# Two attention and expert blocks on one core: statistics a step earlier, elu from h + 1, routing 2 to 3 steps closer, padding rows in a fixed place

## The chip, the cores and the metric

One Trainium2 chip, of which the kernel uses one core. The metric is the device time in microseconds (us) of one execution. A profiled execution also has a span, from the first to the last recorded event; its own time is a little longer.

## What is computed

`x` is 128 graphs of 128 nodes with 128 features, `adj` a 128x128 mask that all graphs share. Four layers follow each other, each added to its input:

```python
x = x + elu(softmax(mask(leaky(s1 + s2))) @ (ln(x) @ W0))          # 1 head
x = x + moe0(ln(x))     # top 2 of 8 experts, relu, weights: softmax of the two logits
x = x + elu(concat_h(softmax(mask(leaky(ei + ej))) @ (ln(x) @ W1[h])))   # 4 heads
x = x + moe1(ln(x))     # top 2 of 8 experts, gelu, weights: the two softmax probabilities
```

Each expert is 128 to 256 to 128. `ln` has no weights, so a constant added to a whole row changes nothing behind it.

## The kernel before

There are two blocks (`l` = 0 and 1), each with two stages.

**The attention stage** walks over 32 quads of 4 graphs (`NQ` = 32). It is a software pipeline written out by hand: every engine has a function `step(t, ...)` that names, in a fixed order, the pieces it does in step t, and each piece belongs to the quad q = t minus a lag. In order of the data: DVE's `row_stats` and `row_moments` (mean and variance), GpSimd's `deviations` (called POOL in the profile; lines L402 and L404, 1/sqrt), scaling of the rows (ACT in block 0, POOL's `scale_rows`, L411, in block 1), transposes, projection and scores on PE, `maxima`, `negated_leaky_max` and `leaky` on DVE (L940, L949, L958), `rectify` and the exponentials on ACT (L766, L774), the product with h (`mix`, L604), `weigh` on DVE (L973, writes `hp`), the elu, and the sum into `X`. In block 1 the sum is POOL's `add_elu` (L418).

Behind it comes **the routing**, on the new rows: statistics again, `transposes2` and `logits` on PE (L616, L628), `take_logits` on DVE (L1012), then for each batch of two quads (16 batches) the chains `first` (8 linked small DVE instructions), `second` (7), `weights` (4), and `place` (5), which gives each row its slot in the DRAM table `rows_by_pair`. There is a region in that table for each of the 28 pairs of experts. `ranks` on PE counts rows for `place`. POOL then scatters the batch's rows with one indirect DMA per graph (L456), 4 in a step. POOL's loop runs 11 steps past the 32 in block 0 and 13 in block 1.

**The expert stage** runs over NT = 155 tiles of 128 rows, each of one pair. When all slots are known, a chain of 22 small DVE instructions (`plan`, L1215 to L1232) makes a table of tiles. SP loads a tile's rows once every scatter has landed. The last tile of a region may run past its rows. For that, 28 DMAs of `no_row` (padding, 66.5 KB each) are written behind the rows of each region in each block, 14 from SP and 14 from ACT (`zero_ends`).

Of the kernel before, what the change touches and what calls it, by code (L numbers as in the profile page):

```python
# [52 lines left out]
def build_program(nc, x, adj, gnn_w, gnn_a, gate_w, gate_b, w1, b1, w2, b2, consts, out):  # L53
# [9 lines left out]
    MOMENTS = NQ + 5  # L63
    SPLIT_LINKS = 5
    N_CONSTS = 7 + len(gate_b) + 2 * HEADS[1]
    FIRST_LINKS, SECOND_LINKS, WEIGHT_LINKS, PLACE_LINKS, PLAN_LINKS = 8, 7, 4, 3, 21
# [4 lines left out]
    rows_dram = nc.dram_tensor("rows_by_pair", (NPAIR * CAP + P, ROW), F32).ap()  # L71
    between = nc.dram_tensor("between_blocks", (NG, P, P), F32).ap()

    with ExitStack() as ctx:  # L74
# [28 lines left out]
        def two(name, shape, dt=F32):  # L103
# [5 lines left out]
        neghalf = sb("neghalf", [P, 2 * QG])  # L109
        xn = two("xn", [P, QG, P])  # L110
# [41 lines left out]
        cst = sb("cst", [P, NE + 5 * NPAIR])  # L152
        rev2 = cst[:, 0:NE]
        pairconst, region, grow_region, grow_lower, grow_upper = (
            cst[:, NE + k * NPAIR:NE + (k + 1) * NPAIR] for k in range(5))
        ones_pair = sb("ones_pair", [P, NPAIR])
        tile_no = sb("tile_no", [P, 2])
        cnt = sb("cnt", [P, NPAIR])
# [4 lines left out]
        shift = sb("shift", [P, NPAIR])  # L163
        le = sb("le", [P, 2, NPAIR])
        lx = sb("lx", [P, 2, NPAIR])
        tvals = sb("tvals", [P, 2, 3])
        tstart = sb("tstart", [P, 2])
        tvalid = sb("tvalid", [P, 2])
        base_i = sb("base_i", [P, NPAIR], I32)
# [31 lines left out]
        rinv_done, hp_done, mn_done, ex_done = sem("rinv_done"), sem("hp_done"), sem("mn_done"), sem("ex_done")  # L201
        pos_added, elu_done, resid_done = sem("pos_added"), sem("elu_done"), sem("resid_done")
# [5 lines left out]
        padded, absorbed = sem("padded"), sem("absorbed")  # L208
# [79 lines left out]
        def zero_ends(eng, pairs):  # L288
            for c in pairs:
                end = eng.value_load(base_i[0:1, c:c + 1], min_val=0, max_val=NPAIR * CAP - P)  # L290
                eng.dma_start(rows_dram[bass.ds(end, P), :], no_row[:, :]).then_inc(padded, 16)

        @block.sync
        def _(sp):
# [5 lines left out]
                     (cst[:, :], consts.partition_broadcast(P))]  # L300
# [20 lines left out]
            for l in range(2):  # L321
# [21 lines left out]
                sp.wait_ge(plan, l * PLAN_LINKS + 1)  # L343
                zero_ends(sp, range(0, NPAIR, 2))
# [979 lines left out]
```

## Time and profile before

| | |
|---|---|
| time, median of 3 runs | 1497.46 us (1493.42 to 1498.78) |
| profiled execution, its own time | 1496.5 us |
| its span | 1494.7 us |
| PE, DVE, ACT, POOL busy | 84%, 81%, 70%, 58% |
| mean granted TensorE clock | 0.919 of full speed |

The attention stage of block 0 and its routing lie from about 13 to 348 us, its experts from 352 to 660; attention of block 1 lies from about 680 to 1184, its experts from 1188 to the end. The shares are averages over these four stages, and each has its own limit. `<-` in a row names what released an engine that sat idle. "issue" is idle time for which the profile shows no releaser.

### The profile page before, as it was taken

Reading aid. Unit: us, or ns where it says so; the run is one execution under the profiler, and the core shown is the slowest. Engines: PE = TensorE matmul, PEld = TensorE weight load, DVE = VectorE, ACT = ScalarE, POOL = GpSimd, SP = SyncE. Lnnn points to the kernel's source line nnn. Section 1 sums busy time; section 2 is a strip of 40 time slices with the busy share of each in tenths; the row PEclk is TensorE's granted clock in tenths of the full one; section 3 lists DMA queues with packets and bytes.
Section 4 is the critical chain, followed back from the end, with each engine's and each line's share of the span. In section 5 each row is a group of like instructions: output and inputs, shape, how many; then the busy total and the mean of one; then the engine's idle time right before and its main releaser. Section 6 shows DMA issues by size and latency. Waiting matters only on the chain. (4 is left out here: it accounts for less than half of the span.)

```text
span 1494.7 us, 38546 instructions
## 1 busy us (share of the span) xinstructions
PE 1251.3 (84%) x10397; PEld 1168.4 (78%) x10450; DVE 1217.1 (81%) x4789; ACT 1040.4 (70%) x3702; POOL 859.9 (58%) x1034
## 2 busy tenths in 40 slices
PE   5888888722999999978999898888883199999998
PEld 4677677612999999976788788878872199999997
DVE  3788888844999999974778999999966199999997
ACT  4877777601666666655999999999971066666665
POOL 2247777767555555543344777777756355555554
PEclk9999999755999999996999999999975599999999
DMA  7401010151222222228000000000002322222221
GB/s 202 105 14 32 32 36 31 37 90 37 71 67 68 74 66 72 64 53 245 28 1 2 23 22 20 22 24 23 22 25 60 72 61 63 71 71 68 69 72 36
DMA packets 118592, 84.09 MB, mean 56 GB/s; under 512 B 23575, under 2 KB 109867, under 8 KB 118384
## 3 DMA queue, kind: packets, MB, share of 16 engines
q1 hardware_dynamic: 96240, 45.45, 12.4%
q0 software_dynamic: 18112, 34.27, 7.2%
q10 hardware_dynamic: 4032, 1.91, 0.9%
q8 instruction: 92, 1.51, 0.4%
q14 instruction: 116, 0.95, 0.2%
HBM read 43.44 MB, written 41.63 MB: 57 GB/s over the span
## 5 line engine op out<-in xcount | busy, mean ns | idle before, releaser
L868 ACT ACTIVATE hh<-bank,wst 128x128 f32<-128x128 f32 x1240 | 353.7, 368 | 186.1 <-PE bank L706 186.1
L706 PE MATMUL bank<-xsT,wst 128*128 128x128 f32 x2480 | 331.9, 277 | 0.0
L718 PE MATMUL bank<-experts,hh 128*128 x2480 | 328.9, 275 | 1.1 <-ACT hh L868 1.1
L456 POOL DMA_INDIRECT rows_by_pair<-X,idx_rows x256 | 256.4, 1002 | 99.2 <-issue 97.0
L706 PEld LDWEIGHTS bank<-xsT,wst 128*128 128x128 f32 x2480 | 305.5, 194 | 0.0
L718 PEld LDWEIGHTS bank<-experts,hh 128*128 128x128 f32 x2480 | 303.2, 193 | 1.5 <-issue 1.5
L774 ACT ACTIVATE ps<-es,negm 128x128 f32<-128x128 f32 x640 | 249.0, 403 | 7.6 <-DVE es L958 7.6
L478 POOL DMA_INDIRECT out_dram<-yo,xs x155 | 160.6, 1036 | 145.9 <-issue 78.9
L478 POOL DMA_INDIRECT between_blocks<-yo,xs x155 | 161.8, 1044 | 139.6 <-DVE yo L1275 73.8
L604 PE MATMUL bank<-hsb,pT 128*128 128x32 f32 (+1 forms) x1280 | 177.3, 285 | 0.8 <-ACT pT L784 0.8
L1252 DVE TENSOR_SCALAR xsn<-xs 128x128 f32<-128x128 f32 x310 | 110.2, 355 | 83.2 <-DMA xs<-rows_by_pair 64.7
L604 PEld LDWEIGHTS bank<-hsb,pT 128*128 128x128 f32 x1280 | 166.5, 203 | 2.1 <-issue 1.0
L862 ACT ACTIVATE xsT<-bank 128x128 f32<-128x128 f32 x310 | 90.9, 293 | 98.4 <-PE bank L700 98.2
L1255 DVE COPY wst<-experts 128x258 f32 x620 | 156.7, 296 | 0.5
L700 PE MATMUL bank<-ident,xsn 128*128 128x128 f32 x310 | 86.3, 278 | 76.5 <-DVE xsn L1252 76.4
L402 POOL TENSOR_SCALAR mv<-mv 128x8 f32<-128x8 f32 (+1 forms) x75 | 21.7, 290 | 200.0 <-DVE mv L931 199.4
L940 DVE TENSOR_REDUCE nmx<-bank 128x4 f32<-128x512 f32 x160 | 108.2, 676 | 27.7 <-PE bank L572 13.9
L774 ACT ACTIVATION_READ_ACCUMULATOR ps<-es,negm 128x1 f32 x640 | 129.8, 203 | 0.0
L1267 DVE SCALAR_TENSOR_TENSOR ya<-bank,xs,xb 128x128 f32<-128x128 f32 x310 | 107.8, 348 | 20.5 <-PE bank L718 6.9
L958 DVE SCALAR_TENSOR_TENSOR es<-bank,rel 128x512 f32<-128x512 f32 x160 | 107.9, 674 | 19.7 <-ACT rel L766 19.3
L920 DVE BATCH_NORM_STATS2 st<-X 128x6 f32<-128x128 f32 x512 | 108.0, 277 | 12.9 <-POOL X L418 6.9
L404 POOL TENSOR_TENSOR mv<-mv,neghalf 128x8 f32<-128x8 f32 (+1 forms) x75 | 112.2, 1496 | 6.3
(153 smaller groups left out, 2497.8 us busy)
## 6 DMA issues: line engine op xcount, KB each, us to landing
xs<-rows_by_pair SPq DMA_DIRECT2D x310, 66.5 KB
X<-in_x_dram SPq DMA_DIRECT2D x32, 256.0 KB, 3.8
X<-between_blocks SPq DMA_DIRECT2D x32, 256.0 KB, 3.9
experts<-in_L_ffn_W_dram SPq DMA_DIRECT2D x32, 128.0 KB, 2.5
rows_by_pair<-X,idx_rows POOLq DMA_INDIRECT x256, 2.4
between_blocks<-yo,xs POOLq DMA_INDIRECT x155
out_dram<-yo,xs POOLq DMA_INDIRECT x155
rows_by_pair<-no_row SPq DMA_DIRECT2D x29, 66.5 KB
```

Source lines behind the costliest of these rows:

```text
L404: pool.tensor_tensor(var, var, neghalf[:, 0:(hi - lo) * QG], ALU.pow).then_inc(rstd, 1)
L456: pool.indirect_dma_start(rows_dram, bass.IndirectOffsetOnAxis(ap=idx_rows[l][:, n:n + 1], axis=0), X[:, n, :], None).then_inc(scattered, 16)
L478: pool.indirect_dma_start(result, bass.IndirectOffsetOnAxis(ap=xs[j][:, ROW - 1:ROW].bitcast(U32), axis=0), yo[j % 4][:, :], None, bounds_ ...
L604: mm = pe.matmul(O_[ph % 2][:, c], p_i, hsb[ph][:, c], start=True, stop=True)
L706: mm = pe.matmul(HH_[k][:, c * P:(c + 1) * P], wst[k][:, c // 2, (c % 2) * P:(c % 2 + 1) * P], xsT[k % 2][:, :], start=True, stop=True)
L718: mm = pe.matmul(y, hh[k % 2][:, 2 * e + c, :], w2_c.rearrange("p a d -> p (a d)"), start=(c == 0), stop=(c == 1))
L774: ins = act.activation(ps[k][:, i * P:(i + 1) * P], es[k][:, i * P:(i + 1) * P], ACT.Exp, bias=negm[ph if l == 0 else u][:, i:i + 1], accu ...
L868: ins = act.activation(hh[k % 2][:, c, :], HH_[k][:, c * P:(c + 1) * P], func, bias=wst[k][:, c // 2, HID + c % 2:HID + c % 2 + 1])
L920: ins = dve.bn_stats(st[j][:, i, g, :], graph(q, g, 0, P))
L940: dve.tensor_reduce(nmx[k][:, :], E_[k][:, :].rearrange("p (b c) -> p b c", b=4), AX_X, ALU.max, negate=True).then_inc(max_done, 1)
L1252: dve.tensor_scalar(xsn[j % 4][:, :], xs[j][:, 0:P], xs[j][:, P:P + 1], xs[j][:, P + 1:P + 2], ALU.subtract, ALU.mult).then_inc(xsn_done, 1)
L1255: copied = dve.tensor_copy(wst[j % 4][:, e, :], experts[:, bass.ds(pair[e], 1), 0:SECOND].rearrange("p a c -> p (a c)"))
```

## The change

1. **Elu.** ACT copies h + 1 out of PSUM instead of h. A row of attention weights sums to 1, so `hp` becomes h' + 1, and elu + 1 = max(min(exp(hp - 1), 1), hp). On ACT, `negated_min` and `exp_neg` (two 128x512 instructions) become one `exp_less`. On DVE in block 0, `add_positive` and `residual` become `elu` and `residual`. In block 1 `elu` keeps its shape, and POOL adds elu + 1; the 1 too much is balanced by b2 of block 0, from which DVE takes 1 once.
2. **Statistics** of the input rows are computed one step earlier (for quad t + 1), and in block 1 POOL scales the rows ahead of `deviations` instead of behind.
3. **Routing.** `ranks`, `weights` and `place` of batch b stand in step 8 + 2b of block 0 (before 10) and 10 + 2b of block 1 (before 12); POOL's scatters follow 3 steps earlier in both blocks. In block 0 PE's `transposes2` moves ahead of the scores, and `take_logits` to the head of DVE's step.
4. **Padding.** Each region starts with 128 padding rows that stay. They are written once, by one DMA of 28 x 128 rows from SP in block 0. A pair's tiles now end with its rows, and the first one may begin in the padding. The plan shrinks to 11 instructions, and `zero_ends` is gone.
5. One more small load stands ahead of the input (`of_pair`).

```diff
-    FIRST_LINKS, SECOND_LINKS, WEIGHT_LINKS, PLACE_LINKS, PLAN_LINKS = 8, 7, 4, 3, 21
+    FIRST_LINKS, SECOND_LINKS, WEIGHT_LINKS, PLACE_LINKS, PLAN_LINKS = 8, 7, 4, 4, 10
...
-        def zero_ends(eng, pairs):
-            for c in pairs:
-                end = eng.value_load(base_i[0:1, c:c + 1], min_val=0, max_val=NPAIR * CAP - P)
-                eng.dma_start(rows_dram[bass.ds(end, P), :], no_row[:, :]).then_inc(padded, 16)
...
-                    sp.dma_start(rows_dram[NPAIR * CAP:NPAIR * CAP + P], no_row[:, :]).then_inc(padded, 16)
+                    sp.dma_start(rows_dram.rearrange("(c n) d -> n c d", c=NPAIR)[0:P],
+                                 along(no_row[:, :], NPAIR)).then_inc(padded, 16)
...
-                for t in range(NQ + 11 + 2 * l):
-                    first, second = t < NQ, 0 <= t - 5 - l < NQ
+                for t in range(-1, NQ + 8 + 2 * l):
+                    first, second = t + 1 < NQ, 0 <= t - 5 - l < NQ
...
+                    if l and 0 <= t < NQ:
+                        scale_rows(t, mv[(t - 1) % RQ][:, 0, :, :])
                     if first or second:
                         deviations(l, t, 0 if first else 1, 2 if second else 1)
-                    if first and l:
-                        scale_rows(t, mv[t % RQ][:, 0, :, :])
...
-                    b, part = divmod(t - 11 - 2 * l, BQ)
+                    b, part = divmod(t - 8 - 2 * l, BQ)
...
-                        act.activation(hsb[(j - 1) % 4][:, :], H_[:, :], ACT.Copy).then_inc(h_copied, 1)
+                        act.activation(hsb[(j - 1) % 4][:, :], H_[:, :], ACT.Copy, bias=1.0).then_inc(h_copied, 1)
...
-                        act.activation(mn[j % 2][:, :], hp[j % 2][:, :], ACT.Relu, scale=-1.0).then_inc(mn_done, 1)
-
-                def exp_neg(t, j):
-                    if there(t, 4, NQ):
-                        act.wait_ge(mn_done, l * NQ + t - 3)
-                        act.activation(ex[j % 2][:, :], mn[j % 2][:, :], ACT.Exp, scale=-1.0).then_inc(ex_done, 1)
+                        act.activation(ex[j % 2][:, :], hp[j % 2][:, :], ACT.Exp,
+                                       bias=minus_one[:, :]).then_inc(ex_done, 1)
...
-                    b, exists = batch(t, 10 + l)
+                    b, exists = batch(t, 8 + 2 * l)
...
+                row_stats(-1, 0)
+                row_moments(-1)
```

On POOL, the end of block 0's attention before, from the last statistics (L402, L404) over the scatters to what builds constants for block 1:

```order
L402 TENSOR_SCALAR mv<-mv 128x4
L404 TENSOR_TENSOR mv<-mv,neghalf 128x4
L449 COPY X<-mv 128x4x2
L456 DMA rows_by_pair<-X,idx_rows 462464x133 x28
L464 MEMSET pick_i 128x2048
```

And the same place now (L398 and L400 are the statistics, L452 the scatter):

```order
L398 TENSOR_SCALAR mv<-mv 128x4
L400 TENSOR_TENSOR mv<-mv,neghalf 128x4
L445 COPY X<-mv 128x4x2
L452 DMA rows_by_pair<-X,idx_rows 462336x133 x16
L460 MEMSET pick_i 128x2048
```

The scatters behind the last statistics went from 28 to 16.

On POOL, one step of block 1's attention before:

```order
L418 TENSOR_TENSOR X<-X,mn 128x4x128
L429 CAST parts<-sums 128x4x8
L432 TENSOR_TENSOR rest<-sums,parts 128x32
L429 CAST parts<-rest 128x4x8
L432 TENSOR_TENSOR rest<-rest,parts 128x32
L429 CAST parts<-rest 128x4x8
L402 TENSOR_SCALAR mv<-mv 128x8
L404 TENSOR_TENSOR mv<-mv,neghalf 128x8
L411 TENSOR_TENSOR xn<-X,mv 128x512
L449 COPY X<-mv 128x4x2
```

The same step now (L414 is the sum into X, L407 the scaling):

```order
L414 TENSOR_TENSOR X<-X,mn 128x4x128
L425 CAST parts<-sums 128x4x8
L428 TENSOR_TENSOR rest<-sums,parts 128x32
L425 CAST parts<-rest 128x4x8
L428 TENSOR_TENSOR rest<-rest,parts 128x32
L425 CAST parts<-rest 128x4x8
L407 TENSOR_TENSOR xn<-X,mv 128x512
L398 TENSOR_SCALAR mv<-mv 128x8
L400 TENSOR_TENSOR mv<-mv,neghalf 128x8
L445 COPY X<-mv 128x4x2
```

The scaling of the rows went from behind the two statistics instructions, which wait for DVE, to ahead of them.

## Rows read from the trace of the kernel before

**Rows 1.** Stretches: length, busy PE, PEld, DVE, ACT, POOL (instructions), clock, DMA share, GB/s.
```profile
90.00:285.00 195.00, 158.91 (x1156) 139.12 (x1157) 167.75 (x811) 149.88 (x440) 140.84 (x158) 0.93 0.10 32
...
776.00:1058.00 282.00, 253.16 (x2269) 227.74 (x2305) 261.73 (x928) 272.92 (x1003) 192.37 (x276) 1.00 0.06 19
...
1188.00:1490.00 302.00, 297.40 (x2635) 296.10 (x2635) 279.37 (x1085) 203.44 (x775) 159.89 (x155) 0.99 0.24 65
```

**Rows 2.** Timeline of POOL, end of the first attention block (start, us, idle before).
```profile
306.19 1.12 POOL L456 DMA_INDIRECT rows_by_pair<-X,idx_rows  x1 [0.55 <-issue]
...
329.77 0.97 POOL L456 DMA_INDIRECT rows_by_pair<-X,idx_rows  x1 [7.12 <-issue]
...
347.45 0.95 POOL L456 DMA_INDIRECT rows_by_pair<-X,idx_rows  x1 [0.30 <-issue]
```

**Rows 3.** Timeline of DVE over the same end.
```profile
292.94 0.68 DVE L973 TENSOR_TENSOR hp<-bank,rinv 128x512 f32<-128x512 f32 x1
...
314.40 0.18 DVE L1116 TENSOR_TENSOR base<-base,bank 128x28 f32<-128x28 f32 x1
...
352.30 0.35 DVE L1252 TENSOR_SCALAR xsn<-xs 128x128 f32<-128x128 f32 x1 [30.08 <-DMA xs<-rows_by_pair]
```

**Rows 4.** Timeline of POOL, end of the second attention block.
```profile
1136.27 1.12 POOL L456 DMA_INDIRECT rows_by_pair<-X,idx_rows  x1 [0.55 <-issue]
...
1165.60 0.96 POOL L456 DMA_INDIRECT rows_by_pair<-X,idx_rows  x1 [7.97 <-issue]
...
1183.28 0.96 POOL L456 DMA_INDIRECT rows_by_pair<-X,idx_rows  x1 [0.30 <-issue]
```

**Rows 5.** Instructions on no_row (ns min/median/max, first and last start); timeline of SP queue.
```profile
L291 ACTq DMA_DIRECT2D rows_by_pair<-no_row x28: 338/339/421, 315.7 to 1164.7; - x28
...
315.79 15.03 SPq L291 DMA_DIRECT2D rows_by_pair<-no_row  x14
```

**Rows 6.** Timeline of POOL, one step of the first block.
```profile
115.26 0.19 POOL L449 COPY X<-mv 128x8 f32<-128x8 f32 x1
...
123.06 0.19 POOL L449 COPY X<-mv 128x8 f32<-128x8 f32 x1
```

**Rows 7.** Timeline of DVE, first hp of either block, last of the second.
```profile
35.45 0.68 DVE L973 TENSOR_TENSOR hp<-bank,rinv 128x512 f32<-128x512 f32 x1
...
713.53 0.68 DVE L973 TENSOR_TENSOR hp<-bank,rinv 128x512 f32<-128x512 f32 x1
...
1121.59 0.68 DVE L973 TENSOR_TENSOR hp<-bank,rinv 128x512 f32<-128x512 f32 x1
```

**Rows 8.** Waits, 180 to 240 us (total, times, longest).
```profile
DVE lg L1012 <- PE bank L628: 6.7, 5, 1.6
```

**Rows 9.** Timeline of ACT, second block, around the elu.
```profile
915.26 0.62 ACT L792 ACTIVATE mn<-hp 128x512 f32<-128x512 f32 x1
915.78 0.26 ACT L752 ACTIVATE partsT<-bank 128x128 bf16<-128x128 bf16 x1
```

**Rows 10.** Waits, 776 to 1058 us.
```profile
DVE mn L991 <- ACT ex L797: 16.7, 21, 1.9
ACT rel L766 <- DVE nmx L940: 9.1, 18, 0.7
```

**Rows 11.** Timeline of POOL and of DVE, second block.
```profile
909.87 1.20 POOL L418 TENSOR_TENSOR X<-X,mn 128x512 f32<-128x512 f32 x1
...
916.86 1.33 POOL L411 TENSOR_TENSOR xn<-X,mv 128x512 f32<-128x512 f32 x1
...
909.53 1.56 DVE L949 SCALAR_TENSOR_TENSOR negm<-nmx 128x4 f32<-128x4 f32 x1
...
917.21 1.00 DVE L949 SCALAR_TENSOR_TENSOR negm<-nmx 128x4 f32<-128x4 f32 x1
```

**Rows 12.** Groups by line on DVE.
```profile
L991 DVE SCALAR_TENSOR_TENSOR mn<-ex,hp 128x512 f32<-128x512 f32 x32 | 23.5, 735 | 31.2 <-ACT ex L797 31.2
...
L983 DVE SCALAR_TENSOR_TENSOR hp<-hp,X 128x512 f32<-128x512 f32 x32 | 21.9, 684 | 0.0
```

More of the change, by code:

```diff
@@ L653, in step @@
                         project(t, j)
+                        transposes2(t)
                         scores(t, j, 0)
                         logits(t)
-                        transposes2(t)
                     else:
-                        late = later(l, t, j, B)
                         for u in range(4):
@@ L663, in step @@
                             if u == 0:
-                                transposes2(late[0])
-                                ranks(late[0])
+                                transposes2(t)
+                                ranks(t)
                             elif u == 1:
@@ L671, in step @@
                                 turn_parts(t, j)
+                                logits(t)
                             else:
                                 scores(t, j, u)
-                                logits(late[0])
                             mix(t, j, u)
@@ L678, in _ @@
                     pe.wait_ge(consts_pool, 12)
-                attention_steps(pe, step, 9 + 2 * l)
+                attention_steps(pe, step, 7 + 2 * l)
                 pe.wait_ge(tvals_done, l + 1)
@@ L848, in step @@
                                 copy_h(t, j)
-                attention_steps(act, step, 8 + 2 * l)
+                attention_steps(act, step, 7 + 2 * l)
                 if l:
                     act.preload_act_table_set("gelu_and_others")
-                act.wait_ge(plan, l * PLAN_LINKS + 1)
-                zero_ends(act, range(1, NPAIR, 2))
                 func = ACT.Gelu if l else ACT.Relu
@@ L1016, in first @@
                 def first(t, n):
-                    b, exists = batch(t, 8 + l)
+                    b, exists = batch(t, 7 + l + (1 if l and n else 0))
                     if not exists:
@@ L1121, in step @@
                         invert_sums(t, j)
+                        take_logits(t)
                         maxima(t, j, 0)
+                        first(t, 0)
+                        weigh(t, j)
+                        first(t, 1)
+                        negated_leaky_max(t, j, 0)
+                        first(t, 2)
+                        place(t, 0)
+                        row_stats(t, 0)
+                        first(t, 3)
+                        place(t, 1)
+                        row_stats(t, 1)
@@ L1123, in step @@
+                        first(t, 4)
+                        weights(t, 0)
+                        row_moments(t)
+                        first(t, 5)
+                        place(t, 2)
+                        weights(t, 1)
+                        leaky(t, j, 0)
+                        first(t, 6)
+                        place(t, 3)
+                        weights(t, 2)
+                        first(t, 7)
+                        elu(t, j)
                         second(t, 0)
-                        weights(t, 0)
@@ L1137, in step @@
-                        leaky(t, j, 0)
-                        second(t, 4)
-                        place(t, 1)
-                        first(t, 0)
-                        add_positive(t, j)
-                        place(t, 2)
-                        first(t, 1)
-                        place(t, 3)
-                        place(t, 4)
-                        take_logits(t)
-                        first(t, 2)
-                        second(t, 5)
-                        residual(t, j)
-                        first(t, 3)
@@ L1151, in step @@
-                        second(t, 6)
-                        for n in range(4, FIRST_LINKS):
-                            first(t, n)
+                        residual(t, j)
+                        place(t, 4)
+                        for n in range(2, SECOND_LINKS):
+                            second(t, n)
                     else:
```

255 lines of the change are left out of this document (114 added, 141 removed).

## The prediction, made before the result was known

> **What bounds the kernel now.** I read busy time by stretch first, since the kernel has four stages with different limits. In the expert stages PE is busy nearly all the time (297.40 of 302.00 us in the second [rows 1]). The change alters nothing inside them, so about 600 us stay as they are. In the attention of block 1, ACT is busy 272.92 of 282.00 us and DVE 261.73 [rows 1]: ACT is the limit, with DVE close behind. In the attention of block 0 nobody is full (DVE 167.75, PE 158.91, ACT 149.88, POOL 140.84 of 195.00 us [rows 1]); a loop through several engines must set the step.
>
> Next I read the two places where an expert stage begins, in the timelines. In block 0 DVE has its last slots (`base`, L1116) at 314.40, yet the first expert instruction waits until 352.30, 30.08 us of it idle for a DMA of rows [rows 3]. What fills this hole is POOL, which is still scattering: from 306.19 to the last start at 347.45, with one stop of 7.12 us [rows 2]. Block 1 has the same picture: scatters from 1136.27 to 1183.28 with a stop of 7.97 us [rows 4]. Fourteen scatters take 347.45 - 329.77 = 17.68 us, so one costs 1.263 us [rows 2].
>
> **The change, term by term.** Every sum is made against the profiled execution's own time, 1496.5 us, which is 1.0 us under the median of the runs.
>
> *Scatters at the end.* POOL runs its steps in order, and its scatters stood 11 steps (block 0) and 13 steps (block 1) behind. Now they stand 8 and 10 behind. That is 3 steps of 4 scatters fewer behind the last statistics, as the order shows for block 0 (28 to 16). 12 x 1.263 = 15.2 us in each block, 30.3 in both. This holds if POOL remains the last. The other candidate is DVE's last slots plus the final 8 scatters (8 x 1.263 = 10.1 us). If DVE came no sooner than today, that would be 314.40 + 10.1 = 324.5 in block 0; POOL's own chain ends at 306.19 + 16 scatters x 1.263 = 326.4. So POOL decides even with DVE as late as before, and DVE will be sooner.
>
> *The stop in the scatters.* SP issues 14 padding DMAs from 315.79 for 15.03 us, and ACT 14 more; the last ones of the kernel are issued at 1164.7 on ACT [rows 5]. The stops of 7.12 and 7.97 us end at 329.77 and 1165.60 [rows 2, 4], both inside or right behind these writes. I take them as caused by the writes. The writes are gone, so the stops are: 15.1 us. The one large padding write now runs at about 40 us, when SP has issued the input, 300 us before its data are needed; if that cover failed, it would cost about the 15 us that the 28 took. The shorter plan saves nothing in time: it runs while POOL scatters. The same goes for the subtraction on b2: 1024 columns at the rate of the 512-column elu (735 ns [rows 12]) would be 1.5 us, and POOL still has 10 us of scatters then.
>
> *Steps of block 0.* From the first `hp` at 35.45 to the last at 292.94 are 31 steps of 8.31 us [rows 7, 3]. ACT loses one instruction of 0.62 us per step [rows 9], DVE trades two of 0.68 for one of 0.74 and one of 0.68, a loss of 0.05 [rows 12]. The loop that ran over ACT (exponentials, then the copy of x2T, then the scaled rows, then PE) gets shorter, as the copy stands ahead of the exponentials. What is the next limit? POOL: from one copy to the next with no wait inside, a step with 4 scatters takes 123.06 - 115.26 = 7.80 us [rows 6]. DVE: 6.7 us of waiting for logits in 60 us, or 7.2 steps [rows 8], leaves 8.31 - 0.93 = 7.38 of its own work. So POOL is next, at 7.80, and I take 7.85. Gain 31 x 0.46 = 14.3 us. Bounds: 0 below, if another loop holds the step at 8.31; above, 31 x 0.7 = 22, if in the steps before the scatters start DVE's 7.38 and not POOL holds, and the dips in the clock (0.93 granted on average [rows 1]) cost less.
>
> *Steps of block 1.* 31 steps from 713.53 to 1121.59, 13.16 us each [rows 7]. On ACT the removed instruction occupies 915.78 - 915.26 = 0.52 us [rows 9]. ACT waits 9.1 us for DVE in 282 us, 0.42 per step [rows 10], so ACT alone would go to 13.16 - 0.42 - 0.52 = 12.22. DVE waits 16.7 us for the exponential of the elu, 0.78 per step [rows 10]; this exponential now comes one instruction sooner, so most of that wait goes, and DVE's own work is 12.38. The next limit is therefore DVE at 12.38, and two engines this close will still wait for each other a little. I take 12.66: half the difference between 12.38 and 12.94 (ACT freed, but with its waits doubled). Gain 31 x 0.5 = 15.5 us. Bounds: 3 us (0.1 per step) if DVE loses what the next paragraph describes, and 31 x 0.78 = 24.
>
> One thing in block 1 speaks against the change. While POOL's `X` sum runs from 909.87 for 1.20 us, a DVE instruction on 4 columns takes 1.56 us [rows 11]; a POOL instruction can hold up DVE for its own length. The scaling `xn` (1.33 us [rows 11]) now starts right behind the sum and the casts instead of at 916.86, and meets other DVE instructions. Today it already stretches a DVE instruction on 4 columns to 1.00 us [rows 11], so 0.33 of its 1.33 us are what it does not cost yet, and 1.33 is the end beyond which it cannot go. I allow 0.5 us per step more in a rival, 15.5 us in all, and nothing in the sum.
> The Trainium skill, "SBUF — State Buffer", section "Who interferes with whom", says that VectorE and GpSimd share one port pair under an exclusive lock held for the whole instruction. By that rule the trace agrees that the loser is blocked, not slowed; the order of the two would decide the step, and the sum would be that of the lock rival below if DVE always lost.
>
> *Start.* One more load ahead of the input adds about 0.5 us. The statistics one step ahead start with the same instructions as before, and gain nothing there.
>
> **Sum.** 30.3 + 15.1 + 14.3 + 15.5 - 0.5 = 74.7 us. 1496.5 - 74.7 = 1421.8, so 1422 us.
>
> **Rivals.**
> 1. *The port takes block 1's gain.* Steps stay near 13.1. For it: DVE has only 0.78 us of waits per step to give, and the small instruction that POOL held up. Against it: the same two POOL instructions run in each step as before, only at another place. 1422 + 15 = 1437.
> 2. *Block 0 keeps its step.* `take_logits` now stands ahead of `maxima` in DVE's step and makes it wait for PE's logits, behind which the whole step stands. For it: DVE's wait is already on the logits [rows 8]. Against it: the logits of the previous step are waited for, and `transposes2` moved forward on PE. 1422 + 14 = 1436.
> 3. *The stops stay*, because something else than padding made them (a queue of POOL's own that fills after many scatters). 1422 + 15 = 1437. Against it: two stops of this size in 256 scatters, each at the padding writes.
> 4. *More than the sum:* steps of 7.6 and 12.4. 31 x 0.25 + 31 x 0.26 = 16 more: 1406.
> 5. *The routing's lag does not shorten the end*, because DVE's last slots come so late that POOL waits for them. Against it the 324.5 and 326.4 above. If these slots were 10 us late in each block, 1442.
> 6. *Slower:* the granted clock of PE. PE is busy 158.91 us in 195 [rows 1], 6.8 us per step at a clock of 0.93, or 6.3 at full clock and 12.6 at the lower level. If the new order left PE at the lower level in all 31 steps, block 0 would take 31 x 12.6 = 391 us, against the 31 x 7.85 = 243 of my sum: 1422 + 147 = 1569. It decides from half of the steps on (75 of 147). The trace has only dips there, and PE gets denser, not idler.
>
> **Chances.** The forecast has 0.46, rivals 1 to 6 have 0.16, 0.12, 0.06, 0.12, 0.05 and 0.03. Of two rivals at once I take no account beyond the range. The forecast's own spread is about 10 us either way. The range 1405 to 1440 takes in rivals 1 to 4 and leaves out 5 and 6 and pairs of them. About 0.5% (7.5 us) is what a measurement of this kernel can tell from no change. Only rival 6 can end there or above: faster 0.96, same 0.015, slower 0.025.
>
> **What the profile after would show.** The scatters behind the last statistics of each block number 16 and 20, at 1.26 us, with no stop of over 2 us; the hole on DVE ahead of block 0's experts shrinks from 30 to about 10 to 15 us. The `hp` starts stand 7.8 to 7.9 us apart in block 0, with POOL hardly idle there, and about 12.65 in block 1, with DVE's wait for `ex` gone. The expert stages keep their length within 2 us. I would be wrong if POOL waited for slots at the end, if a stop remained, or if DVE instructions in block 1 were stretched by more than before.

## The result, and the profile after

The changed kernel took 1450.81 us (median of 4 runs, 1449.29 to 1463.69), the kernel before 1496.68 on the same chip (1493.42 to 1498.78): a ratio of 0.9717, 95% interval 0.9693 to 0.9741. It is faster, but by 46 us and not by 75; 1422 was predicted and the range ended at 1440. The profiled execution took 1451.59 us (span 1449.8), against 1496.5 (span 1494.7) before, so the two spans differ by 44.9 us.

The stretches of the changed kernel that answer to [rows 1], with the same columns:
```profile
90.00:275.00 185.00, 160.51 (x1153) 141.38 (x1151) 166.65 (x798) 138.09 (x414) 147.95 (x161) 0.92 0.11 35
776.00:1033.00 257.00, 246.61 (x2060) 219.56 (x2060) 230.97 (x832) 236.62 (x877) 180.24 (x263) 0.91 0.07 21
1142.00:1440.00 298.00, 295.65 (x2616) 294.54 (x2617) 276.63 (x1079) 203.05 (x771) 157.11 (x152) 0.99 0.24 65
```
Look at the second row. In the attention of block 1 PE is now busy 246.61 of 257 us, where it was 253.16 of 282, and its granted clock has fallen from 1.00 to 0.91. ACT, the limit before, is busy 92% instead of 97%.

The first and last `hp` of each block on DVE (start, us), for [rows 7] and the first row of [rows 3]:
```profile
36.82 0.68 DVE L958 TENSOR_TENSOR hp<-bank,rinv 128x512 f32<-128x512 f32 x1
281.15 0.68 DVE L958 TENSOR_TENSOR hp<-bank,rinv 128x512 f32<-128x512 f32 x1
682.45 0.68 DVE L958 TENSOR_TENSOR hp<-bank,rinv 128x512 f32<-128x512 f32 x1
1092.93 0.68 DVE L958 TENSOR_TENSOR hp<-bank,rinv 128x512 f32<-128x512 f32 x1
```
31 steps of 7.88 us in block 0 (8.31 before), and 31 of 13.24 in block 1 (13.16 before).

POOL's timeline at the end of block 0, then of block 1, for [rows 2] and [rows 4]:
```profile
296.21 1.12 POOL L452 DMA_INDIRECT rows_by_pair<-X,idx_rows  x1 [0.55 <-issue]
300.47 0.97 POOL L452 DMA_INDIRECT rows_by_pair<-X,idx_rows  x1 [3.14 <-issue]
...
318.65 0.96 POOL L452 DMA_INDIRECT rows_by_pair<-X,idx_rows  x1 [0.30 <-issue]
...
1118.97 0.95 POOL L452 DMA_INDIRECT rows_by_pair<-X,idx_rows  x1 [3.38 <-issue]
...
1136.65 0.96 POOL L452 DMA_INDIRECT rows_by_pair<-X,idx_rows  x1 [0.30 <-issue]
```
The stops of 7.12 and 7.97 us are shorter, but still there. And DVE's hole ahead of block 0's experts, 30.08 us in [rows 3]:
```profile
323.90 1.93 DVE L1225 TENSOR_SCALAR xsn<-xs 128x128 f32<-128x128 f32 x1 [15.76 <-DMA xs<-rows_by_pair]
```

From these rows the 44.9 us divide without a rest:

| stretch | before, us | after, us | gained | predicted |
|---|---|---|---|---|
| start to first `hp` | 35.45 | 36.82 | -1.4 | -0.5 |
| 31 steps of block 0 | 257.49 | 244.33 | 13.2 | 14.3 |
| last `hp` to last scatter, block 0 | 54.51 | 37.50 | 17.0 | 22.3 |
| to first `hp` of block 1 | 366.08 | 363.80 | 2.3 | 0 |
| 31 steps of block 1 | 408.06 | 410.48 | -2.4 | 15.5 |
| last `hp` to last scatter, block 1 | 61.69 | 43.72 | 18.0 | 23.1 |
| to the end | 311.42 | 313.15 | -1.7 | 0 |

Block 1's steps hold 17.9 of the 29.8 us that are missing, the two ends 10.4.

**What block 1 looks like inside.** The steps are not even. Four `hp` starts in a row:
```profile
799.83 0.68 DVE L958 TENSOR_TENSOR hp<-bank,rinv 128x512 f32<-128x512 f32 x1
813.46 0.69 DVE L958 TENSOR_TENSOR hp<-bank,rinv 128x512 f32<-128x512 f32 x1
829.39 0.69 DVE L958 TENSOR_TENSOR hp<-bank,rinv 128x512 f32<-128x512 f32 x1
842.35 0.68 DVE L958 TENSOR_TENSOR hp<-bank,rinv 128x512 f32<-128x512 f32 x1
```
Steps of 13.63, 15.93 and 12.96 us. Over the whole block, 12.6 and 13.6 alternate for the most part, and six steps of 14.9 to 16.4 us stand between them. Stretches of 3 us through the second of the three (columns as in [rows 1]; the clock is the third number from the end):
```profile
817.00:820.00 3.00, 3.00 (x31) 3.00 (x28) 2.97 (x16) 3.00 (x13) 1.35 (x3) 1.00 0.00 0
820.00:823.00 3.00, 3.00 (x21) 2.37 (x20) 2.73 (x11) 2.58 (x11) 2.39 (x3) 0.69 0.02 5
823.00:826.00 3.00, 3.00 (x16) 2.45 (x16) 2.33 (x8) 2.97 (x12) 2.30 (x3) 0.50 0.13 45
826.00:829.00 3.00, 3.00 (x25) 2.83 (x24) 0.60 (x2) 1.20 (x2) 2.62 (x5) 0.67 0.13 45
829.00:832.00 3.00, 2.78 (x26) 2.38 (x26) 3.00 (x7) 2.58 (x11) 1.63 (x4) 1.00 0.01 3
```
From 817 on PE is busy without a gap at full clock; then the granted clock goes to 0.50, that is from 2.4 to 1.2 GHz, for some 7 us, and comes back. DVE and ACT run dry behind it (0.60 and 1.20 us busy of 3). I call this a dip. There are seven between 739 and 1018 us; the kernel before has none in the same stretch [rows 1].

What PE did just before the clock fell:
```profile
816.18 0.39 PE L556 MATMUL bank<-maskneg,identb 128*128 128x512 bf16 x1 [0.55 <-DVE es L943]
...
817.29 1.07 PE L526 MATMUL bank<-W,xnT 128*128 128x128 f32 x8
818.19 0.96 PE L535 MATMUL bank<-wa,xnT 128*128 128x8 f32 x8
819.00 0.22 PE L545 MATMUL bank<-identb,parts 128*128 128x128 bf16 x1
819.06 1.01 PE L624 MATMUL bank<-Wg,xn2T 128*128 128x8 f32 x8
819.92 1.06 PE L600 MATMUL bank<-hsb,pT 128*128 128x32 f32 x8
820.82 0.82 PE L581 MATMUL bank<-ident,ps 128*128 128x128 f32 x4
821.43 0.63 PE L556 MATMUL bank<-maskneg,identb 128*128 128x512 bf16 x1
```
The same matmul of 512 columns (L556) takes 0.39 us at full clock and 0.63 in the dip. Busy without a gap does not mean many columns: from 817.29 until the fall no matmul has more than 128 columns, and the summands (L535) and the logits (L624) have 8 each. Since the change only the parts (L545) stand between these two; before, matmuls of 512 columns did. Such a run stands in front of all seven dips. The Trainium skill, "TensorE: Matmul & The Clock Gate", section "Part 1: The HAM clock gate", says that the throttled state is the default and that activity releases it. PE's busy time alone would speak against it; the instructions ahead of the fall leave it open.

### The profile page after: what moved, and what is told of

Same layout as the page of the kernel before. It is cut to its first block and busy times, and to the rows that moved or that the text cites. A ratio compares the mean times of both kernels' runs of the same rounds, so it can differ in the third digit from the quotient of the medians.

```text
span 1449.8 us, 38157 instructions
## 1 busy us (share of the span) xinstructions
PE 1270.0 (88%) x10450; PEld 1183.1 (82%) x10450; DVE 1211.1 (84%) x4768; ACT 1014.4 (70%) x3638; POOL 865.7 (60%) x1040
## 3 DMA queue, kind: packets, MB, share of 16 engines
q1 hardware_dynamic: 95808, 45.38, 13.2%
## 5 line engine op out<-in xcount | busy, mean ns | idle before, releaser
L452 POOL DMA_INDIRECT rows_by_pair<-X,idx_rows x256 | 257.1, 1004 | 97.3 <-issue 90.2
L600 PE MATMUL bank<-hsb,pT 128*128 128x32 f32 (+1 forms) x1280 | 183.9, 291 | 0.8 <-ACT pT L779 0.8
L600 PEld LDWEIGHTS bank<-hsb,pT 128*128 128x128 f32 x1280 | 173.3, 210 | 2.1 <-issue 1.0
L769 ACT ACTIVATION_READ_ACCUMULATOR ps<-es,negm 128x1 f32 x640 | 136.4, 213 | 0.0
L925 DVE TENSOR_REDUCE nmx<-bank 128x4 f32<-128x512 f32 x160 | 109.2, 683 | 28.2 <-PE bank L568 15.3
L581 PE MATMUL bank<-ident,ps 128*128 128x128 f32 x640 | 108.5, 295 | 20.1 <-ACT ps L769 11.9
L400 POOL TENSOR_TENSOR mv<-mv,neghalf 128x8 f32<-128x8 f32 (+1 forms) x77 | 118.4, 1538 | 6.4
L943 DVE SCALAR_TENSOR_TENSOR es<-bank,rel 128x512 f32<-128x512 f32 x160 | 107.7, 673 | 16.1 <-ACT rel L761 15.7
```

The lines of the kernel that those rows point to most:

```text
L400: pool.tensor_tensor(var, var, neghalf[:, 0:(hi - lo) * QG], ALU.pow).then_inc(rstd, 1)
L452: pool.indirect_dma_start(rows_dram, bass.IndirectOffsetOnAxis(ap=idx_rows[l][:, n:n + 1], axis=0), X[:, n, :], None).then_inc(scattered, 16)
L600: mm = pe.matmul(O_[ph % 2][:, c], p_i, hsb[ph][:, c], start=True, stop=True)
L769: ins = act.activation(ps[k][:, i * P:(i + 1) * P], es[k][:, i * P:(i + 1) * P], ACT.Exp, bias=negm[ph if l == 0 else u][:, i:i + 1], accu ...
L925: dve.tensor_reduce(nmx[k][:, :], E_[k][:, :].rearrange("p (b c) -> p b c", b=4), AX_X, ALU.max, negate=True).then_inc(max_done, 1)
```

## The experiments

"Before" was run on the same chip each time (1493.2 to 1498.7). In block 1, "step" is the mean of the 31 steps, and "clock" the granted clock of a stretch of its middle part. Both come from the profiled execution, the time from all; the two can differ by several us. The changed kernel itself gave 1450.81 in one set of runs and 1445.52 in another (`after_again`), with intervals of the ratio that do not overlap, so a difference of 5 us between two kernels of different sets shows nothing.

**First: is it the port, the PE load, or ACT?** Four kernels. `scale_behind` puts POOL's scaling of the rows back behind its small instructions:
```diff
-                    if l and 0 <= t < NQ:
-                        scale_rows(t, mv[(t - 1) % RQ][:, 0, :, :])
                     if first or second:
                         deviations(l, t, 0 if first else 1, 2 if second else 1)
+                    if l and 0 <= t < NQ:
+                        scale_rows(t, mv[(t - 1) % RQ][:, 0, :, :])
```


> The changed kernel with one thing undone: in block 1 POOL scales the rows behind the statistics again, not ahead of them. Port theory: this gives back what DVE loses to the moved POOL instruction, 0.3 to 0.5 us per step, 1436 to 1441. Clock theory: no more than 3 us of difference, 1448 to 1454, with as many dips.

Measured: 1452.12 us (ratio 0.9757, 0.9702 to 0.9812), step 13.24. Rival 1 of the prediction, as it was priced, falls: moving the scaling back does not return 0.3 to 0.5 us a step. It does not follow that the place is free, since the pattern is another one: ten dips instead of seven, clock 0.90 from 776 to 1033, and no step over 14.3 us. A dip thus need not make a long step.

`two_act` gives ACT back the instruction that the change took from it, on a tile that nobody reads:
```diff
                         act.wait_ge(hp_done, l * NQ + t - 3)
+                        if l:
+                            act.activation(spare[:, :], hp[j % 2][:, :], ACT.Relu, scale=-1.0)
```


> The changed kernel, but in block 1 ACT does a second 128x512 instruction in each step's elu (a Relu into a spare tile that nobody reads). Theory 1, the granted clock of PE: block 1's steps lose their gain because the denser schedule brings PE's clock down for moments; with ACT 0.52 us per step slower the steps get back to about 13.3 us but the dips go or get fewer, so the time rises by 5 us or less (1451 to 1456). Theory 2, DVE is the limit in block 1 (ports): ACT's work is hidden, also about 1451, but the dips stay as they are. Theory 3, ACT is still the limit: 31 x 0.52 = 16 us more, 1467.

Measured: 1459.89 us (0.9775, 0.9736 to 0.9814), step 13.58. Between the theories; a dip in nearly every second step (12 between 713 and 1034 us), clock 0.87.

`no_mask1` takes work from PE: the mask's matmul of 512 columns is left out in block 1, four times a step.
```diff
-                    pe.matmul(e[:, :], identb[:, :], along(maskneg[:, :], 4), start=True, stop=False)
+                    if l == 0:
+                        pe.matmul(e[:, :], identb[:, :], along(maskneg[:, :], 4), start=True, stop=False)
```


> The changed kernel without the matmul that adds the mask to the scores in block 1 (the mask is left out there, so the output differs): PE loses 4 instructions of 512 columns per step, about 0.9 us of 12.6. Clock theory: fewer or no dips in block 1, so the 15 us that lie between the steps of 14.9 to 16.4 us and the ordinary ones come back: 1433 to 1440. Port theory: PE has slack there, 1448 to 1452.

Measured: 1468.7 us (0.9831, 0.9815 to 0.9848), step 13.51 in a profiled execution of 1459.9. Both expectations missed: it is slower than the changed kernel, and the dips are there. PE lost work, but what it lost were its matmuls of 512 columns.

`elu_alone` is the kernel before with only the new elu (`h + 1`, one exponential, `max` and `add` on DVE).


> The kernel before with the elu from h + 1 alone (ACT one instruction fewer in both blocks; the subtraction on b2), nothing moved. If ACT was the limit of block 1 and nothing else stands in the way: 31 x 0.5 = 15 us less, 1481. Clock theory: the denser block 1 has dips already here, and 5 us or less remain, 1490 to 1496. Block 0 should give 0 to 5 us by itself.

Measured: 1479.52 us (0.9897, 0.9878 to 0.9915). Block 0 keeps 8.32 us a step, block 1 falls from 13.16 to 12.78 at clock 1.00: 31 x 0.38 = 11.8 us. So the elu does bring most of the 15.5 us that block 1 was to gain, and something else takes it away.

The same stretch of the two, `elu_alone` first:
```profile
800.00:1040.00 240.00, 218.54 (x1974) 197.59 (x2004) 228.76 (x814) 230.00 (x852) 170.93 (x250) 1.00 0.07 21
```
```profile
800.00:1040.00 240.00, 215.97 (x1830) 197.31 (x1856) 214.24 (x765) 220.87 (x817) 168.12 (x249) 0.93 0.07 22
```
PE is busy 218.54 us with no dip in the one and 215.97 us with dips in `no_mask1`. PE's mean busy share does not tell whether dips come.

**Second: the ends.** `pads_again` writes the 28 paddings again where they were written before, behind the plan:
```diff
+                sp.wait_ge(plan, l * PLAN_LINKS + 1)
                 sp.wait_ge(padded, 16)
+                pad_again(sp, range(0, NPAIR, 2))
```


> The changed kernel with the 28 padding DMAs of each block put back at their old moment (14 from SP, 14 from ACT, onto the fixed padding, values unchanged). Theory: a stop of 3.1 to 3.5 us belongs to POOL's own queue and the padding writes lengthened it to 7 to 8. Then both stops grow by about 4 to 4.6 us: 1451 + 8 to 9 = 1460. Rival, the writes cost nothing and the stop differs for another reason: 1451.

Measured: 1460.23 us (0.9768, 0.9726 to 0.9811; span of the profile 1449.9), stops of 3.16 and 3.20 us. The expected 1460 came out in the median and by luck: the stops did not grow. The plan is now ready after the stop (SP issues at 300.87, the stop ends before), so the writes and the stop no longer meet, and the kernel does not test what it was made for. In `elu_alone`, where they meet as before, the stops were 6.35 and 5.90 us. That the writes lengthen a stop is thus argued, not shown.

`pool_more_code` puts 64 small memsets into POOL's program ahead of the steps.


> The changed kernel with 64 tiny memsets on POOL at the start, where it is idle. In both kernels one stop of 3.1 us or more stands ahead of the 114th indirect DMA of each of the four stages. If the stop is counted in DMAs, it stays ahead of the 114th. If it comes from where the instruction stands in POOL's program, it moves to an earlier scatter in the first stage.

Measured: 1454.75 us (one execution), stops of 3.14 and 3.16 us, before the same scatter. In every kernel it is the 114th indirect DMA of a stage. The kernel before shows it in its expert stages too, where no padding is written:
```profile
589.62 1.05 POOL L478 DMA_INDIRECT between_blocks<-yo,xs  x1 [3.45 <-issue]
```
The first stop of `elu_alone` and that of `pool_more_code`:
```profile
329.64 0.96 POOL L458 DMA_INDIRECT rows_by_pair<-X,idx_rows  x1 [6.35 <-issue]
```
```profile
298.41 0.96 POOL L459 DMA_INDIRECT rows_by_pair<-X,idx_rows  x1 [3.16 <-issue]
```

`scatter_late` puts the scatters back to 11 and 13 steps:
```diff
-                    b, part = divmod(t - 8 - 2 * l, BQ)
+                    b, part = divmod(t - 11 - 2 * l, BQ)
```


> The changed kernel with POOL's scatters 3 steps later again (11 and 13 steps behind), all else as changed. If POOL's queue of scatters sets the start of the experts: 2 x 12 x 1.263 = 30 us more, 1481. If DVE's slots did: 1451.

Measured: 1482.11 us (0.9901, 0.9875 to 0.9927), 31.3 above the changed kernel's median; the two profiled spans differ by 27.5. From the last `hp` to the last scatter it takes 52.79 and 59.08 us instead of 37.50 and 43.72, so 15.3 and 15.4 us more. The price of a step of lag holds.

**Third: does more work on PE bring dips?** `dense_before` is the kernel before with the summands of block 1 made twice (four more matmuls of 8 columns), some 1 us of PE work a step:
```diff
-                    for g in range(QG):
-                        mm = pe.matmul(T_[:, g * 2 * H:(g + 1) * 2 * H], xnT[(j - 1) % 2][:, g * P:(g + 1) * P],
-                                       wa[:, :], start=True, stop=True)
+                    for _ in range(2):
+                        for g in range(QG):
+                            mm = pe.matmul(T_[:, g * 2 * H:(g + 1) * 2 * H], xnT[(j - 1) % 2][:, g * P:(g + 1) * P],
+                                           wa[:, :], start=True, stop=True)
```


> The kernel before with one thing added: in block 1 PE computes the summands of the scores twice (4 more matmuls, about 1 us of a step of 13.4 in which PE had 1.2 us of waits for DVE). Clock theory: PE's activity brings dips of the granted clock into a stretch that had none, and the time rises by more than the work itself (which lies in waits): 1503 to 1520. Rival, no link between PE's activity and the clock in block 1: clock 1.00 from 776 to 1058 as before, 1497 to 1501.

Measured: 1548.07 us (1.0331, 1.027 to 1.0392), step 14.66, clock 0.91 between 800 and 1040:
```profile
800.00:1040.00 240.00, 228.13 (x1916) 205.92 (x1915) 197.72 (x716) 213.52 (x773) 148.42 (x215) 0.91 0.05 17
```
`dense_elsewhere` doubles the logits of block 1 instead (`for _ in range(1 + l)` around the loop of `logits`), about as much work.


> The kernel before with as much added to PE as in the run that did the summands twice (4 fp32 matmuls of 8 columns per step of block 1), but at another place: the logits are done twice, in the last quarter, where the run of fp32 matmuls without a wait is shorter. Bunch theory: few or no dips, 1497 to 1508. Load theory: as many dips as with the summands done twice, 1535 to 1555.

Measured: 1516.45 us (1.0139, 1.0111 to 1.0168), step 13.66, clock 0.95. The same kind of addition costs 51 us at one place and 18 at another, each against the kernel before of its own set. The first is more than was expected (1503 to 1520), the second lies between both expectations.

`bunch_before` is the kernel before with block 1's logits in PE's third quarter, where the change has them:
```diff
                                 turn_parts(t, j)
+                                logits(late[0])
                             else:
                                 scores(t, j, u)
-                                logits(late[0])
```


> The kernel before with the same line moved the other way: block 1's logits in the third quarter of PE's step, behind projection, summands and parts. Bunch theory: dips appear in 776 to 1058 us, where the kernel before had a clock of 1.00, and the time rises by 8 to 20 us (1505 to 1517). Load theory: PE's work per step is unchanged at the old pace of 13.2 us, so no dips, 1494 to 1500.

Measured: 1503.62 us (1.0045, 1.0029 to 1.0061): three dips (787, 814 and 964 us), step 13.32, a little under what the theory of the bunch expected. `logits_u3` is the reverse in the changed kernel, logits back behind `scores` of the fourth quarter.


> The changed kernel with one line moved back: in block 1 PE's logits stand behind the fourth scores of the step again, not right behind projection, summands and parts in the third quarter. The work of PE per step is the same. Theory of the bunch (dips of the granted clock follow a long run of fp32 matmuls without a wait): the dips in block 1 go or are rare, steps about 12.8, time 1432 to 1440. Theory of the mean load of PE: the dips stay, 1448 to 1454. Theory that the order of PE costs nothing: the same 1448 to 1454.

Measured: 1478.15 us (0.9849, 0.9812 to 0.9887); a profiled execution of 1464.32 with step 13.67, many steps of 15.1 and 11.6, clock 0.89. All expectations missed. My simple form of the theory (three kinds of PE work bunched in one quarter) falls; with the other pieces at their new places the old place of the logits is worse. The falls there stand behind projection, summands, parts and `mix`, without the logits.

`after_again`, the changed kernel once more in five rounds:


> The changed kernel once more, on the same chip as the three others, for a direct comparison: 1449 to 1454, with dips in block 1 in most executions.

Measured: 1445.52 us (0.9654, 0.9627 to 0.968), a little under the 1449 to 1454 expected; step 13.34 in the profiled execution, which was one of the slow ones of the set (1453.45).

**Fourth: which part of the change brings them.** `elu_bunch` is `elu_alone` with the logits moved as in `bunch_before`.


> elu_alone (the kernel before with the new elu alone) with block 1's logits in the third quarter. Theory (elu's faster pace with the logits in the third quarter is enough for chained dips): step 13.2 or more, granted clock below 0.95 in block 1, about 1490 us or more. Rival (it needs the statistics or the closer lag as well): one or two single dips as in bunch_before, 1478 to 1484 us.

Measured: 1503.39 us (1.0046, 1.0032 to 1.006), step 13.24, clock 0.93 between 800 and 1040, 16.1 to 16.3 us in every fourth step. One moved piece on PE takes all of the elu's 14 us (`elu_alone` against the kernel before of its set) and more.

`light_after` is the changed kernel with block 1's summands made for one graph of four (`for g in range(1)`), some 0.7 us less of PE work a step.


> The changed kernel with block 1's summands made for one graph of each four only (leaves out three of four; about 0.7 us of PE work a step less). Theory (PE without waits after a dip carries the dips on): the dips are gone or rare, step 12.4 to 12.9 us, granted clock above 0.97, span 1430 to 1442. Rival (PE's load plays no part): step 13.2 and span 1446 to 1452 as in the changed kernel.

Measured: 1439.9 us (0.961, 0.9585 to 0.9635), clock 0.99, 12.6 and 13.6 in turn, mean 13.12. Before the last steps the clock falls only at 748 and, for half as long, at 994. So with fewer small matmuls most dips went in this execution, and the uneven pair stayed: that is a second loss, without the clock. The row of the clock:
```profile
800.00:1040.00 240.00, 214.11 (x1855) 188.09 (x1882) 225.68 (x785) 227.82 (x848) 173.01 (x255) 0.99 0.07 22
```

`old_order1` is the changed kernel with block 1's routing as before: all pieces at their old steps and quarters on PE, ACT and DVE, scatters 12 steps behind. Of DVE's table, as an example:
```diff
                             if u == 0:
-                                first(t, 1)
-                                first(t, 2)
+                                second(t, 0)
+                                weights(t, 0)
...
                             elif u == 2:
-                                second(t, 0)
-                                place(t, 3)
-                                weights(t, 0)
+                                first(t, 0)
```


> The changed kernel with the routing order of block 1 as it was before (steps and quarter of each piece, scatters 12 steps behind), everything else as changed: block 0, padding, statistics, elu. Theory (the moved routing of block 1 is what brings the dips of the granted clock): no dips, granted clock 1.00 in block 1, step 12.7 to 12.8 us as in elu_alone instead of 13.24, so 14 us less over 31 steps, and some 10 us more at the end of the block (two steps longer lag of the scatters over four graphs each); span near 1445, 1441 to 1448. Rival (the dips come from the denser block 0, the statistics or elu): dips stay, step 13.2, and the longer lag is added: about 1461.

Measured: 1438.95 us (0.9619, 0.9603 to 0.9635), step 12.56, clock 0.99 in block 1. 31 x (13.24 - 12.56) = 21.1 us come back in the steps of the profiled executions, more than expected; 9.8 of them go again at the end of the block, where the last scatter now stands 53.47 us behind the last `hp` and not 43.72. The new routing of block 1, order and lag together, is what took them; the rest of the change is still in this kernel.

`old_order_closer` keeps these quarters and moves every piece of block 1's routing one step nearer (scatters 11 behind):
```diff
-                    b, exists = batch(t, 12 if l else 8)
+                    b, exists = batch(t, 11 if l else 8)
```


> old_order1 with every piece of block 1's routing one step sooner (scatters 11 steps behind instead of 12), each in the same quarter of its step as before. Theory (it is the place of the pieces inside the step, not the closeness, that costs 0.3 us a step and brings the dips): block 1's step stays 12.5 to 12.8 us at a granted clock of 0.98 or more, and the end of the block is one step of four scatters shorter, 5 us: span about 1432, 1429 to 1436. Rival (the closeness, or which of the two steps of a pair a piece stands in, matters): dips or a pattern of unequal steps with a mean of 13.1 to 13.3, span 1445 or more.

Measured: 1435.38 us (0.9596, 0.957 to 0.9622), the fastest of all. Step 12.50:
```profile
681.10 0.68 DVE L958 TENSOR_TENSOR hp<-bank,rinv 128x512 f32<-128x512 f32 x1
1068.55 0.68 DVE L958 TENSOR_TENSOR hp<-bank,rinv 128x512 f32<-128x512 f32 x1
```
```profile
755.00:1013.00 258.00, 246.13 (x2157) 217.75 (x2191) 239.99 (x878) 248.94 (x932) 188.25 (x273) 0.99 0.07 23
```
Beside the changed kernel's 776 to 1033 above: PE is as busy (246.13 of 258 against 246.61 of 257) and ACT is the limit again (248.94), but the clock is 0.99. One step closer costs nothing in the old order. The changed kernel is one step closer still, and its order is another; which of these two, or which single piece, takes the 21 us no run tells apart.

`light_short` is `light_after` with POOL's scaling in block 1 cut from 512 to 16 columns (it leaves the scaling of the others out), to see whether the scaling makes the longer step.


> light_after (one graph's summands of four) with POOL's scaling of the rows in block 1 cut from 512 columns to 16 (leaves the scaling of the other columns out), so that it holds up DVE for 0.2 us at most instead of 1.1. Theory (in every second step of block 1 the scaling holds up a DVE instruction on 4 columns by 0.8 us, which makes the pattern 12.6 and 13.6 us without any dip): both steps 12.6 or less, about 15 us less than light_after, span about 1427. Rival (the pattern comes from the longer routing pieces of the even steps themselves): pattern stays, step 13.1, span 1438 to 1442.

Measured: 1437.17 us (0.9602, 0.957 to 0.9635), step 12.81, with 12.1 and 13.6 in turn. The shorter step became shorter by 0.5, the longer one did not change. The theory is half wrong: the scaling holds DVE up in the shorter step. The dips are back: with `light_after`'s matmuls on PE the clock is 0.94 from 800 to 1040, with falls at 852, 879, 1009 and 1036. So less work on PE is not enough to keep them away.

What happens in the longer one? `light_after` on POOL, DVE and ACT, from its timelines:
```profile
873.14 1.19 POOL L414 TENSOR_TENSOR X<-X,mn 128x512 f32<-128x512 f32 x1
...
872.65 1.71 DVE L934 SCALAR_TENSOR_TENSOR negm<-nmx 128x4 f32<-128x4 f32 x1
...
876.03 0.22 DVE L1054 TENSOR_REDUCE den<-EX 128x8 f32<-128x64 f32 x1 [0.48 <-ACT EX L806]
876.17 0.68 DVE L925 TENSOR_REDUCE nmx<-bank 128x4 f32<-128x512 f32 x1
...
875.72 0.28 ACT L806 ACTIVATE EX<-lm 128x72 f32<-128x72 f32 x1
876.88 0.60 ACT L761 ACTIVATE rel<-bank 128x512 f32<-128x512 f32 x1 [0.88 <-DVE nmx L925]
```
An instruction on 4 columns takes 1.71 us and ends at 874.36, when POOL's sum ends (874.33). DVE then waits 0.48 us for `EX`, is late with `nmx`, and ACT, the engine with the least to spare, stands 0.88 us. In `old_order_closer` `EX` is 4.6 us old when it is read, and no such wait exists:
```profile
879.40 0.21 DVE L1054 TENSOR_REDUCE den<-EX 128x8 f32<-128x64 f32 x1
```
The Trainium skill, "SBUF — State Buffer", section "Who interferes with whom", says that a DVE instruction with two SBUF inputs contends with a GpSimd instruction that reads SBUF. The two ends above, 0.03 us apart, agree.

`exp_sooner` takes that wait away in the changed kernel:
```diff
                                 copy_x2T(t)
+                                exp_logits(t)
                             elif u == 1:
                                 copy_xT(t, j)
-                                exp_logits(t)
```


> The changed kernel with ACT's exponential of the routing's logits one quarter sooner in block 1 (some 3 us ahead of DVE's reading of it). Theory (in the longer step DVE waits for EX by 0.5 to 0.8 us, is late with the maximum behind it, and ACT then waits for that by 0.9 us): DVE's wait den<-EX is gone, the longer step of a pair is 12.9 to 13.1 us instead of 13.6 where no dip falls on it, and the mean 12.9 to 13.1 with the dips: 4 to 9 us less than the changed kernel, span 1441 to 1446. Rival (the maximum is late for another reason): the wait goes and the pair keeps 26.2 us, span 1448 to 1452.

Measured: 1451.25 us (0.9719, 0.9667 to 0.9772), step 13.29, clock 0.87. The wait is gone and nothing is gained. PE is busy 236.81 of 240 us:
```profile
800.00:1040.00 240.00, 236.81 (x1922) 212.18 (x1921) 207.92 (x763) 220.84 (x815) 169.28 (x247) 0.87 0.07 22
```
There are twelve dips now instead of seven, so the rival's figure may have come out for another reason than the rival's. What the `EX` wait costs alone is not told apart by this.

## Why the prediction was wrong, by its steps

*Steps of block 1: the step that failed.* The prediction took half a microsecond per step, 15.5 us, from ACT's and DVE's waits. 2.4 us were lost. The budget of these two engines was right: with the old routing order the step is 12.50 to 12.56 us, a little under the forecast's 12.66. What failed is that the term gave the moved routing no cost at all. It costs 31 x 0.68 = 21.1 us (`old_order1` against the changed kernel). The part of the dips I estimate from the step list: the six long steps make 93.8 us, and six of 13.6 would make 81.6, so some 12 us are dips. The rest, some 9 us, would be the uneven pair; `light_after` shows it at clock 0.99. The split is rough, since `scale_behind` has ten dips, no long step, and the same mean.

One number of the term does not come out: 12.22 with the waits doubled from 0.42 to 0.84 is 13.06 and not 12.94. Half way from 12.38 that is 12.72, a gain of 13.6 us instead of 15.5. It changes nothing in what failed.

DVE's wait for `ex`, 16.7 us in [rows 10], fell as the prediction said, to 7.6; others took its place. From the waits of the changed kernel, 776 to 1058 us:
```profile
ACT rel L761 <- DVE nmx L925: 14.6, 19, 1.3
...
DVE slm L1078 <- PE bank L639: 8.7, 7, 3.1
DVE mn L970 <- ACT ex L785: 7.6, 13, 1.9
DVE den L1054 <- ACT EX L806: 7.0, 10, 1.4
```
ACT's wait for DVE went up from 9.1 to 14.6, and the two on `slm` and `den` belong to routing pieces that now stand right behind what they need.

*Rival 6*, the clock, was about the right quantity at the wrong place. It was priced only as a lower clock in all steps of block 0, and set aside because "PE gets denser, not idler". Denser in busy time it was, and the clock fell all the same, behind runs of small matmuls. That these runs bring the dips fits nearly all the kernels: the dips come when 8-column matmuls are added next to each other (`dense_before`, `bunch_before`), stay when only 512-column ones are taken away (`no_mask1`), and get fewer when 8-column ones are (`light_after`). It was not tested alone, and `light_short` and `logits_u3` show that it is not the whole account. In block 0 the clock stayed (0.92, 0.93 before).

*Rival 1*, the port, was to cost 0.5 us a step through the moved scaling. `scale_behind` shows nothing of that (13.24 both ways), though with more dips; `light_short` shows 0.5 us in every second step from the scaling itself. A DVE instruction held by POOL is in the picture, but in the old order as well: 1.56 us in [rows 11].

*The stops: named the wrong cause.* 15.1 us were to go, 4.0 + 4.6 = 8.6 went. The padding writes did not make the stops. Rival 3 was this, and was half right: a stop of 3.1 to 3.4 us stays. It was 5.9 to 8.0 us where the padding writes ran at the same time, in the attention stages of the kernel before and of `elu_alone`. Against the rival stood "two stops of this size in 256 scatters", but the trace of the kernel before had 3.45 and 3.47 us before the 114th indirect DMA of its expert stages as well.

*The lag* gave 13.0 + 13.4 = 26.4 us (the two ends without the stops) instead of 30.3. The three steps of lag are worth what the prediction said (`scatter_late`, 15.3 and 15.4 us at the two ends). Missing are about 2 us in each block. In block 0 the trace shows 1.8 of them: POOL's last statistics (L398, 294.03) stand 12.9 us behind the last `hp`, 11.1 before. Why, no run shows.

*Block 0's steps:* 7.88 us where 7.85 was predicted, with POOL as the next limit. `elu_alone` keeps 8.32, so here the gain is the statistics' and the routing's, not the elu's.

*The start* cost 1.4 us instead of 0.5. Rivals 2, 4 and 5 did not happen.

## What to carry to other kernels

Where two engines of a step are nearly full, an engine with some idle time is not free of cost: the same work on PE cost 18 or 51 us here by its place in the step, and a routing one step closer was free in the old order, while the new order, another step closer, cost 21 us. Before a gain is booked from two engines' waits, ask what the third does when these waits go, and look at the granted clock by stretches of a few microseconds, not by its mean, and at what PE does ahead of a fall: busy time does not show how many columns a matmul has. When a change joins several moves, price each apart: the best kernel here, 1435 us, is the change with block 1's routing order left as it was.

## What the runs showed that was not expected

- PE's granted clock falls from 2.4 to 1.2 GHz for some 7 us at a time, sometimes 10, while the profile shows PE busy without a gap. In the changed kernel six steps are 1.3 to 2.8 us longer than 13.6. Kernels with dips also vary more from run to run: 1453 to 1466 us for `two_act`, 1438 to 1441 for `old_order1`. What exactly brings a dip stays open. The mean busy share does not: 96% at clock 0.99 in `old_order_closer`, 90% at 0.93 in `no_mask1`. In the changed kernel all seven dips come behind a run of small matmuls (projection, summands, parts, logits, `mix`) without a wait; the same run stands in every step, and most are not followed by a dip. This was seen and not tested alone.
- POOL stops for 3.1 to 3.5 us before the 114th indirect DMA in each of the four stages (two attention blocks, two expert stages), where no padding writes run beside it, and in `pool_more_code` 64 more instructions on POOL did not move it. The Trainium skill, "DMA: Bandwidth & Descriptors", section "The descriptor swizzle", counts nine read and nine write descriptors for each DMA engine in one transfer of 1 MiB to 128 partitions. As an estimate from that figure, if a scatter here had as many, 114 of them would make 1026 of each kind; no run here shows how many it has. Nor does a run explain that the count begins anew in each stage.
